# A fused cross-attention and mixture-of-experts kernel: FFN tiles opened from a partial routing table, and the key products in one block

## What was changed

The tile table is built twice. `EARLY` = 20 tiles that are full with the rows of batches 0 to 13 alone are tabled first (`full_tiles` during batch 15, `early_table` right after it) and opened at once; the table of the other 19 (`all_rows`, `late_table`) is made between tiles. Each engine's tile loop takes a function `then(t)`, called after step t, which holds the routing of batches 14 and 15, and a function `between`, called before step 16, behind which the full table is used. The padding is written by SyncE alone, before step 16. During batch 15 the second softmax normalisation comes ahead of the scatters of batch 13 and the LayerNorm of batch 14; the transposes and router of batch 14 move behind the attention. The split hidden tile `hs` moves from `ot_s` to `wq_s`, and the first hidden products use three PSUM banks. Apart from that, the key products of a batch do all products over 128 rows first and then all products over 64 rows, instead of alternating for each m.

```diff
+EARLY = 20
+LATE = NT - EARLY
+EARLY_BATCHES = BATCH - 2
...
-        hs = ot_s[:].rearrange("p a m n -> p (a m n)").rearrange("p (s a f n) -> p s a f n", s=2, a=2, f=FT)
+        hs = wq_s[:].rearrange("p a k n -> p (a k n)").rearrange("p (s a f n) -> p s a f n", s=2, a=2, f=FT)
...
-        def run_tiles(eng, step):
+        def run_tiles(eng, step, between, then=lambda t: None):
             for t in range(UNROLL):
-                step(t, t)
-            loops = (NT - UNROLL) // UNROLL
-            with eng.Fori(1, loops) as i:
+                step(t, t, False)
+                then(t)
+            split, loops = (EARLY - UNROLL) // UNROLL, (NT - UNROLL) // UNROLL
+            with eng.Fori(1, split) as i:
                 for j in range(UNROLL):
-                    step(i * UNROLL + j, j)
+                    step(i * UNROLL + j, j, False)
+            between()
+            with eng.Fori(split, loops) as i:
+                for j in range(UNROLL):
+                    step(i * UNROLL + j, j, True)
             for t in range(loops * UNROLL, NT):
-                step(t, t)
+                step(t, t, True)
...
# SyncE
+            def fill_up():
+                sp.wait_ge(pad_made, 5)
+                sp.wait_ge(tab_done, 2)
+                for e in range(EXPERTS):
+                    r = sp.value_load(pads[0:1, e:e + 1], min_val=0, max_val=EXPERTS * REGION - RT)
+                    sp.dma_start(rows_dram[bass.ds(r, RT), :].rearrange("(c p) n -> p c n", p=P), pad_rows
+                                 ).then_inc(pad_in, 16)
+                sp.wait_ge(scattered, 16 + 16 * TOPK * TILES)
+                sp.wait_ge(pad_in, 16 * EXPERTS)
+                sp.wait_ge(tab_done, 3)
+            sp.wait_ge(tab_done, 1)
+            sp.wait_ge(scattered, 16 + 16 * TOPK * TPB * EARLY_BATCHES)
+            sp.wait_ge(t_mm, 8 * BATCH)
             for t in range(UNROLL):
-                load(t, t)
-            run_tiles(sp, step)
+                load(t, t, False)
+            store_last()
+            run_tiles(sp, step, fill_up)
...
# GpSimd: body of batch 15, tail, FFN
-                if routed:
+                if routed and not last:
                     scatter(b - 2, 0)
-                if not first:
+                if not first and not last:
                     rstd_2(b - 1)
                 normalise(b, 1)
+                if last:
+                    rstd_2(b - 1)
+                    scatter(b - 2, 0)
...
+            def then(t):
+                if t == 2:
+                    router_gap(BATCH - 1)
+                if t == 3:
+                    row_low(BATCH - 1)
+                    weigh_picks(BATCH - 1)
+                    scatter(BATCH - 1, 0)
+                    scatter(BATCH - 1, 1)
...
# ScalarE, FFN
+            def then(t):
+                if t == -1:
+                    normalise_2(BATCH - 1)
+                if t == 0:
+                    x2t_copy(BATCH - 1)
+                if t == 3:
+                    gap_e(BATCH - 1)
+                    row_high(BATCH - 1)
...
# VectorE: full_tiles() in the body of batch 15, ahead of its second maxima; then
-            place_rows(BATCH - 2, pick_experts(BATCH - 2))
-            residual(BATCH - 1)
-            place_rows(BATCH - 1, pick_experts(BATCH - 1))
-            ffn_dve(dve)
+            early_table()
+            chains = [pick_experts(BATCH - 2)]
+            attended(BATCH - 1)
+            def then(t):
+                if t == -2:
+                    statistics(BATCH - 1)
+                if t == -1:
+                    place_rows(BATCH - 2, chains[0])
+                if t == 1:
+                    dve.wait_ge(row_meta, BATCH - 1)
+                    chains.append(pick_experts(BATCH - 1))
+                if t == 2:
+                    place_rows(BATCH - 1, chains[1])
+                    all_rows()
+            ffn_dve(dve, then, late_table)
...
+            def full_tiles():
+                link(dve.scalar_tensor_tensor(out=counts[:], in0=next_row[:], scalar=float(RT - 1), in1=reg0[:],
+                                              op0=ALU.subtract, op1=ALU.subtract))
+                count_tiles()
+                link(dve.tensor_tensor_scan(ends[:], tiles_e[:], zero8[:], 0.0, ALU.add, ALU.add))
+            def early_table():
+                link(reached(past, ends, EARLY))
+                dve.tensor_reduce(e_of[:], past, AX, ALU.add)
+                link(spread((past, past_n), tiles_e, EARLY))
+                link(dve.tensor_reduce(start_of, past_n, AX, ALU.add))
+                link(dve.tensor_tensor(row_of, tnum[:, 0:EARLY], start_of, ALU.subtract))
...
# TensorE, key products
+            def key_products(w, out, ctx, rest):
                 for m in range(PAIRS // 2):
+                    for half in (0, 1):
+                        o = (2 * m + half) * P
+                        for i, (a, c) in enumerate(THREE):
+                            pe.matmul(out(m, half), w[:, a, o:o + P], ctx(c), start=(m + i == 0), stop=False)
+                for m in range(PAIRS // 2):
                     for i, (a, c) in enumerate(THREE):
+                        for half in (0, 1):
+                            last_of[0] = pe.matmul(
+                                out(m, half), w[half * CDR:half * CDR + CDR, a, ID + m * P:ID + m * P + P],
+                                rest(c, half), start=False, stop=(m == PAIRS // 2 - 1 and i == 2))
...
# TensorE, end of attention and FFN
             body(BATCH - 1, False, True)
+            transpose_2(BATCH - 2)
             project(BATCH - 1, 0)
-            rank(BATCH - 2)
+            pe.wait_ge(slots, BATCH - 1)
+            router(BATCH - 2)
             project(BATCH - 1, 1)
-            transpose_2(BATCH - 1)
-            pe.wait_ge(slots, BATCH)
-            router(BATCH - 1)
-            rank(BATCH - 1)
-            ffn_pe(pe, product)
+            def then(t):
+                if t == -1:
+                    rank(BATCH - 2)
+                if t == 0:
+                    pe.wait_ge(slots, BATCH)
+                    transpose_2(BATCH - 1)
+                if t == 1:
+                    router(BATCH - 1)
+                if t == 2:
+                    rank(BATCH - 1)
+                if t == 3:
+                    pe.wait_ge(slots, BATCH + 1)
+            ffn_pe(pe, product, then)
...
# TensorE, start of the FFN
             transposes(0, 0)
             transposes(1, 1)
-            hidden(0, 0)
-            run_tiles(pe, step)
+            pe.wait_ge(picks_done, BATCH - 1)
+            pe.wait_ge(x1_done, BATCH)
+            hidden(0, 0, False)
+            then(-1)
+            run_tiles(pe, step, lambda: pe.wait_ge(tab_done, 3), then)
```

More of the change, by code:

```diff
@@ L159, in build @@
         tnum = sb("tnum", [P, NT], F32)
-        e_of = sb("e_of", [P, NT], F32)
+        e_of = sb("e_of", [P, EARLY], F32)
         wt = sb("wt", [P, UNROLL, SUB], F32)
         token_of = sb("token_of", [P, UNROLL, SUB], I32)
-        table = sb("table", [1, 2, NT], I32)
+        table = sb("table", [1, 2, EARLY], I32)
+        table_all = sb("table_all", [1, 2, NT], I32)
+        adds_early = sb("adds_early", [1, EARLY], I32)
+        adds_all = sb("adds_all", [1, NT], I32)
+        e_of_all = sb("e_of_all", [P, NT], F32)
+        earlier = sb("earlier", [1, NT + NT % 2], F32)
+        new_expert = sb("new_expert", [1, NT], F32)
+        used = sb("used", [P, EXPERTS], F32)
+        rest = sb("rest", [P, EXPERTS], F32)
+        base = sb("base", [P, EXPERTS], F32)
+        delta = sb("delta", [P, EXPERTS], F32)
         pads = sb("pads", [1, EXPERTS], I32)
@@ L374, in heads_bank, with x2_bank, router_bank @@
             return ps[:, (4, 6, 5, 7)[k], :]
[L376 to L381, removed]
+        x_bank, out_bank = (ps[:, n, :] for n in (4, 5))
+        def x2_bank(b):
+            return ps[:, 2 if isinstance(b, int) and b >= BATCH - 2 else 6, :]
+        def router_bank(b):
+            return ps[:, 2 if isinstance(b, int) and b == BATCH - 1 else 3, :]
@@ L383, in landed, with rank_bank, h_ps @@
+        def rank_bank(b):
+            return ps[:, 2 if isinstance(b, int) and b >= BATCH - 2 else 3, :]
+        H_BANKS = ((3, 4), (5, 3), (4, 5), (3, 4))
+        H_FREED_BY = ((0, 0), (0, 1), (2, 3), (4, 5), (7, 8))
+        def h_ps(t, j, half):
+            if isinstance(t, int) and t < UNROLL:
+                return ps[:, H_BANKS[t][half], :]
+            return ps[:, ((3, 4), (5, 2))[j % 2][half], :]
         def landed(t):
             return 16 * SUB * (t // 2) + 16 * SUB
-        def run_tiles(eng, step):
+        def run_tiles(eng, step, between, then=lambda t: None):
@@ L415, in load, with tiles_of, ffn_sp, step @@
+            for t in range(loops * UNROLL, NT):
+                step(t, t, True)
+        def tiles_of(whole):
+            return table_all if whole else table
+        def ffn_sp(sp, store_last):
+            def load(t, slot, whole):
```

(158 more changed lines are left out.)

103 lines of the change are left out of this document (29 added, 74 removed).

## What the kernel has to compute

```python
# attention: 16 heads of 64; each LoRA term has rank 32
q = ln(x) @ Wq + lora_q;  k = ctx[:, :73] @ Wk + lora_k;  v = ctx[:, :73] @ Wv + lora_v
out = attn(q, k, v) + attn(q, ctx[:, 73:] @ Wk_ipa, ctx[:, 73:] @ Wv_ipa)
x = x + out @ Wo + bo + lora_o
# FFN: 8 experts, each token goes to its best two
logits = ln(x) @ gate_w                       # 256 -> 8
w = softmax(top2(logits))
x = x + sum over the two experts e of w_e * (silu(ln(x) @ w1[e]) @ w2[e])   # 256 -> 512 -> 256
```

## Where the time went without the edit

| | before |
|---|---|
| median of three runs | 773.17 us |
| the profiled execution's own time, and its span in the trace | 773.27 us, 771.4 us |
| busy: TensorE matmul, VectorE, ScalarE, GpSimd | 680.9, 541.7, 451.0, 493.2 us |
| granted TensorE clock, 40 slices (tenths) | 9998899999999999999999999875999999999998 |
| TensorE busy, 40 slices (tenths) | 6537899999999999999999998642999999999994 |

### Its profile

One profiled execution on the slowest core, in us unless ns is written; L12 is line 12 of the kernel. 1 busy time (PEld: TensorE's weight loads), 2 busy tenths in 40 slices (PEclk: granted clock), 3 DMA queues, 4 the chain that ended last, 5 costly groups with the idle time before them and its releaser, 6 DMA issues.

```text
span 771.4 us, 22937 instructions
## 1 busy us (share of the span) xinstructions
PE 680.9 (88%) x7980; PEld 568.0 (74%) x7981; DVE 541.7 (70%) x1213; ACT 451.0 (58%) x766; POOL 493.2 (64%) x582
## 2 busy tenths in 40 slices
PE   6537899999999999999999998642999999999994
PEld 2225688788887877887888887531988889888993
DVE  3853679898889888988988898622555555555552
ACT  1435878777877877787778776510444344343441
POOL 3025555887787788778877877752365566565665
PEclk9998899999999999999999999875999999999998
DMA  9921101211121121112112111016255655554550
GB/s 254 300 59 44 32 20 33 75 38 53 56 69 34 44 74 44 60 44 74 37 49 62 59 44 53 33 42 197 50 87 89 93 95 86 88 96 77 90 84 0
DMA packets 51550, 56.24 MB, mean 73 GB/s; under 512 B 15104, under 2 KB 45824, under 8 KB 51520
## 3 DMA queue, kind: packets, MB, share of 16 engines
q1 hardware_dynamic: 36048, 37.41, 17.3%
q0 software_dynamic: 14384, 17.33, 13.2%
q10 hardware_dynamic: 1088, 1.08, 0.4%
HBM read 30.67 MB, written 25.76 MB: 73 GB/s over the span
## 4 chain that ended last, share of the span: by engine, by line
PE 68%; issue 8%; DMA 5%; SPq 5%; ACT 5%; DVE 4%; POOL 3%; POOLq 1%; DVEq 0%; ACTq 0%
PE ps L1359 43%; PE ps L1466 5%; PE ps L1418 3%; PE ps L1429 3%; PE ps L1476 2%; DMA out_x<-pt_s,token_of 2%; PE ps L1456 2%; PE ps L1533 2%; PE ps L474 2%; PE ps L1421 2%; PE ps L1524 2%; DVE ot_s L1123 2%; PE ps L1432 1%; DMA pt_s<-in_wo 1%; ACT ot_s L926 1%
## 5 line engine op out<-in xcount | busy, mean ns | idle before, releaser
L448 POOL DMA_INDIRECT out_x<-pt_s,token_of x78 | 125.6, 1611 | 31.7 <-issue 31.1
L527 ACT ACTIVATE q_s<-ps 128x512 f32<-128x512 f32 x78 | 46.5, 597 | 132.6 <-PE ps L1359 132.1
L600 DVE TENSOR_TENSOR ot_s<-q_s,ot_s 128x512 f16<-128x512 f32 x78 | 54.0, 692 | 86.0 <-ACT ot_s L531 64.0
L1359 PE MATMUL ps<-q_s,ffnw 128*128 128x256 f16 x936 | 110.1, 275 | 0.0
L1359 PE MATMUL ps<-ffnw,ot_s 128*128 x936 | 108.7, 273 | 0.1
L778 POOL TENSOR_TENSOR prob<-prob,mx 128x1168 f32<-128x1168 f32 x64 | 77.6, 1233 | 38.8 <-DVE mx L1186 38.8
L1359 PEld LDWEIGHTS ps<-ffnw,ot_s 128*128 128x128 f16 x936 | 90.1, 98 | 13.1 <-issue 1.3
L1359 PEld LDWEIGHTS ps<-q_s,ffnw 128*128 x936 | 90.7, 99 | 10.7 <-issue 0.2
L1123 DVE SCALAR_TENSOR_TENSOR pt_s<-ps,pt_s 77x512 f16<-77x512 f32 x128 | 82.3, 682 | 18.8 <-ACT pt_s L926 12.1
L1359 PE MATMUL ps<-wo_s,ot_s 128*128 128x256 f16 x768 | 89.4, 273 | 4.5 <-DVE ot_s L1123 4.5
L1359 PE MATMUL ps<-xt_s,wq_s 128*128 128x256 f16 x768 | 90.5, 280 | 1.9 <-DVE xt_s L1123 1.9
(11 more groups left out here) (186 smaller groups left out, 1278.1 us busy)
## 6 DMA issues: line engine op xcount, KB each, us to landing
prob<-rows_dram SPq DMA_DIRECT2D x39, 264.0 KB
wstage<-in_ffn_w SPq DMA_DIRECT2D x16, 512.0 KB, 3.5
x_sb<-in_x SPq DMA_DIRECT2D x4, 1024.0 KB, 11.8
out_x<-x_sb SPq DMA_DIRECT2D x16, 256.0 KB
out_x<-pt_s,token_of POOLq DMA_INDIRECT x78
rows_dram<-wstage ACTq DMA_DIRECT2D x4, 264.0 KB
rows_dram<-wstage SPq DMA_DIRECT2D x4, 264.0 KB
pt_s<-in_wq SPq DMA_DIRECT2D x2, 512.0 KB, 4.8
```

Of the source, the lines that this page charges most:

```text
L448: pool.indirect_dma_start(out_rows, bass.IndirectOffsetOnAxis(ap=token_of[:, j % UNROLL, c:c + 1], axis=0), y_sb[:, j % UNROLL, c, :], Non ...
L527: act.activation(h32[:, half, :], h_ps(j, half), ACT.Silu, scale=1 / WSCALE).then_inc(silu_done, 1)
L600: dve.tensor_tensor(hs[:, j % 2, 1, 2 * half:2 * half + 2, :].rearrange("p f n -> p (f n)"), h32[:, half, :], hs[:, j % 2, 0, 2 * half:2 * ...
L1359: last = pe.matmul(o, lhs(a, n), rhs(c, n), start=(i == 0), stop=(i == len(steps) - 1))
```

## Measured

Run time went down by 3.1%.

| | before | after |
|---|---|---|
| median of four runs | 773.01 us | 748.83 us (746.96 to 753.71) |
| ratio, 95% interval | | 0.9691 (0.9623 to 0.9759) |
| the profiled execution's own time, span in the trace | 773.27, 771.4 us | 753.71, 751.9 us |
| in the trace: TensorE transposes the x of batch 15, first hidden product, end | 444.19, 536.91, 771.4 us | 437.09, 500.50, 751.9 us |

The profiled execution after is the slowest of its four, so the traces differ by 19.5 us where the medians differ by 24.2.

The account below looks back on a forecast made before the run. Where the change acts, a serial chain and not an engine was taken to bound the kernel; afterwards TensorE is full. 773 - 31 - 1.5 + 2.5 + 5 - 1.5 = 746.5, so 747 us expected, range 739 to 758.

Parts of the forecast that it names:

- The opening, 31 us: Handover from attention to FFN: first tile depends on batches 0 to 13 only, so hidden(0) starts near 506, 31 us earlier.
- a net 2 us earlier: Batch 15: second normalisation moves ahead of the scatters and batch 14's LayerNorm, behind a piece of the table; net 2 us earlier.
- wholly beside the projections: Before the first tile: early table and tile loads run beside batch 15's projections, which end near 504; loads took about 3 us.
- its 4.30 us at a low clock should become about 2.8: First hidden product of the FFN: 4.30 us at a low clock becomes about 2.8, a further 1.5 us gained.
- Routing inside the tiles, 2.5 us of TensorE's time: Full TensorE stretch: router, transposes and ranks of batches 14 and 15 now stand there, giving back about 2.5 us.
- some 5 us together: FFN tiles: GpSimd's four last scatters, VectorE's table work and the padding before tile 20 stall TensorE by some 5 us.
- about 0.1 us a batch, 1.5 in all: Key products in attention: fewer switches of row mode save about 0.1 us a batch, 1.5 us in all.
- The way to the other side: FFN tiles: GpSimd falls behind on scatter and adds, padding blocks loads, over 25 us of new stalls: 775; no separate chance.

## Looking back

### Why the prediction came out close, and where its steps were wrong

The kernel went from 773.0 to 748.8 us, ratio 0.9691 (0.9623 to 0.9759); 747 us was forecast, with a range of 739 to 758. The main cause is the one forecast: the first FFN tile no longer waits for the routing of the last two batches. Counted from the transposes of batch 15's x, the first hidden product comes after 63.4 us instead of 92.7. With the opening alone, and the old key products, the kernel took 756.6 against 770.9 us, ratio 0.9831: about 13 us of the gain. With the key block alone it took 764.0, ratio 0.9923: about 6 us. The 5 us that the two leave open lie within the intervals. The total was hit because mis-sized terms went opposite ways, stalls in the FFN against the key block; that it came within 2 us is luck, the range is not.

- **The opening, 31 us: 29.3 measured.** The order was right. The second softmax normalisation, said to come a net 2 us earlier, came 2.7 us earlier by the same count (42.9 us before, 40.2 after). The loads do not run wholly beside the projections, as was said: they are issued at 494.47, and TensorE, done with the projections near 495.5, waits 2.77 us for the first rows.
- **The first hidden product, "its 4.30 us at a low clock should become about 2.8": wrong in the profiled execution.** It takes 5.25 us there. TensorE had waited for rows just before, and the granted clock, 1.00 from 488 to 497 us, is 0.53 from 500 to 506 and 1.00 again from 506 to 512. In the traces of four variants with the same opening it took 2.79 to 3.54 us, one of them behind a wait of 2.72 us, as long as the 2.77 here. So a short wait can bring the lower clock as well, but need not, and the term differs from run to run by more than the 1.5 us that were put on it.
- **Routing inside the tiles, 2.5 us of TensorE's time and "some 5 us together" of stalls: too small.** The FFN from the first hidden product on grew by 16.9 us (234.5 to 251.4), where the terms of the prediction make 6.0 (2.5 + 5 - 1.5). TensorE's own extra work was less than the 2.5 us: one router, one set of transposes and two rank products delay it by 1.7 (the transposes and router of batch 14 run before the first tile). What failed is the stall. Tiles 16 to 18 alone took 24.9 us where the same three took 17.1: TensorE waits for the second table itself (4.16 us idle, then products at a granted clock of 0.56), a wait that the diff shows and that the prediction had only as a share of the 5 us. Tiles 6 to 9 took 3.2 us more than the same tiles before: with GpSimd's four row scatters put four tiles later they took 24.2 us instead of 26.4 (23.2 before), and tiles 10 to 13 took 27.1 instead of 23.0, so most of it follows the scatters. Another 2.7 us lie in tile 2 of this trace, 0.8 of them the router and 1.4 gaps without a releaser, and 1.2 in the first tile.
- **Which of two waits at tile 16.** With the second table made early and the padding left in place the kernel took 752.4 us, ratio 0.9772, not less than the change: TensorE then waited 7.37 us for rows that are loaded behind the padding. With both made early it took 743.0, ratio 0.9627, and tiles 16 to 18 are back at 5.7 to 5.9 us. Both waits were there, one behind the other, and each, with the slow products behind it, costs more than the 5 us that all stalls together were given.
- **The key block, "about 0.1 us a batch, 1.5 in all": too small by a factor of four.** The block takes 1.58 instead of 2.16 us, and a batch 26.22 instead of 26.60 us. The prediction read 0.51 us for an m step (0.54 on average, 2.16 / 4) and took a fifth of a step for all that the alternation costs in a batch; a step in the block costs (1.00 + 0.58) / 4 = 0.40 us. Of the 0.58 us saved in a batch 0.38 are left: TensorE now stands 0.53 us for GpSimd's normalisation right behind the block, and gets back some 0.3 us later, where a wait for VectorE is gone.
- **The way to the other side** (GpSimd behind on scatters and adds for tile after tile, over 25 us) did not come: behind tile 18 the tiles of the changed kernel are at 5.7 to 6 us.

Not settled: what stops TensorE and ScalarE, for up to some microseconds, around a batch of row scatters; why the tile of step 8, in which ScalarE loads a function table, stays long when the scatters move; and why the changed kernel's runs spread over 0.9% (746.96 to 753.71).

### What to carry to other kernels

When work is threaded into a stretch where one engine is full, list every wait that this engine itself does there, and behind each the wait that it covers: taking away only the one that the trace names may show the next at the same length. A stage opened early pays for what is still unfinished when it has to be used, so the second table and the padding belong where their inputs are ready, not where their results are needed. Small matmuls that use half the rows were cheaper here in one block than alternating with full-row ones (1.58 us against 2.16 for the same 48), and a term repeated in every batch deserves a closer price than one that occurs once. A step read from a single trace, like a product at a low clock, is worth comparing over several before a rule is made of it.

### What the runs showed of the hardware

A VectorE operation with two operands in SBUF (the on-chip memory) was stretched by GpSimd's. The timeline of the changed kernel; the first and the last VectorE row are the same operation, on 160 and on 152 columns, and the GpSimd casts are the same operation too:

```profile
489.15 1.98 DVE L609 TENSOR_TENSOR xn<-ends,tnum 128x160 f32<-128x160 f32 x1
...
489.78 1.16 POOL L910 TENSOR_TENSOR row_words<-x2n,row_words 128x512 f16<-128x512 f32 x1
...
494.75 0.19 POOL L924 CAST row_words<-top_i 128x2 f32<-128x2 uint32 x1
...
538.22 1.66 POOL L924 CAST row_words<-top_i 128x2 f32<-128x2 uint32 x1
...
606.02 0.31 DVE L609 TENSOR_TENSOR xn<-ends,tnum 128x152 f32<-128x152 f32 x1
```

Beside GpSimd's operations the comparison took 1.98 us and ended at 491.13, 0.19 us after GpSimd's (490.94); with GpSimd waiting it took 0.31. In the four variants with the early table it took 1.90 to 1.95 us at the same place. In the other direction the cast took 1.66 instead of 0.19 us while VectorE split hidden tiles. The stretched comparison put some 1.7 us into the path of the first table. The Trainium skill, "SBUF — State Buffer", section "Who interferes with whom", says that a VectorE instruction with two SBUF inputs contends with a GpSimd instruction that reads SBUF, over a port pair that is locked for one of them at a time; the trace agrees, 1.98 against 0.31 us.

The 48 key products of a batch took 1.58 us in one block and 2.16 alternating: those over 64 rows 0.58 / 24 = 24 ns each against 0.21 / 6 = 35, the full-row ones 42 ns against some 50. The Trainium skill, "TensorE: Matmul & The Clock Gate", section "The mechanism", says that a weight load overlaps matmuls in flight only where its rows differ from theirs; the full-row products here do not follow that: from 624.68 to 751.90 us of the changed kernel, where all weights have 128 rows, weight loads of 103.36 us and matmuls of 116.49 us fit into 127.22. So what makes the block cheaper is not isolated by any run here.
